# GpSimd waits that follow from another wait are left out, in the index DMAs and three normalisations

### What is the reference?

```python
x = x + quantise(gn(x))     # argmin over 1024 codes of |x|^2 + |e|^2 - 2 x e, then take(e.T, index)
x = x + sigmoid(f g^T) h    # f, g, h: 1x1 products of gn(x), attention along each image row
x = x + gate(gn(x)) * gn(x) # gate = sigmoid of softmax(x0 x1) weighted x2, over all 4096 positions
x = x + layernorm(linear attention(gn(x)))   # qkv with 4 heads of 32, then w_out
```

### What does the change do?

Five kinds of `wait_ge` of GpSimd are taken out: 512 ahead of the gathers, 128 ahead of the subtractions of layer 0, 128 and 96 ahead of those of layer 1, and 128 ahead of those of layer 3, 992 in all. ScalarE waits on the same counts before it writes `n_hi` or `o_hi`, and GpSimd still waits for that write. Ahead of a gather the wait for VectorE's index stays. No arithmetic, buffer or order of instructions changes.

```diff
 def l0_norm(im, g, part):
     if part < 3:
         return
-    pool.wait_ge(*l0_scored.room(im, 2 * (g * GT + GT) - 1, 4 * GT))
     pool.wait_ge(*l0_hi.after(im, g))
     nc.gpsimd.tensor_tensor(n_lo[:, g % 2, :, :], n_x[:, g % 2, :, :], n_hi[:, g % 2, :, :],
                             ALU.subtract).then_inc(l0_lo.sem, 1)

 def index(im, t):
     g, u = t // GT, t % GT
-    pool.wait_ge(*l0_turned.room(im, t // 2, 4))
     pool.wait_ge(*l0_indexed.after(im, t))
     nc.gpsimd.indirect_dma_start(
...
 def l1_norm(im, g):
-    pool.wait_ge(*l1_hed.room(im, 2 * g + 1, 4))
     pool.wait_ge(*l1_hi.after(im, g))
-    if g > 1:
-        pool.wait_ge(*l1_fged.after(im, g - 2))
     nc.gpsimd.tensor_tensor(n_lo[:, g % 2, :, :], n_x[:, g % 2, :, :], n_hi[:, g % 2, :, :],
                             ALU.subtract).then_inc(l1_lo.sem, 1)
...
 def l3_norm(im, g):
-    pool.wait_ge(*l3_qved.room(im, g, 2))
     pool.wait_ge(*l3_hi.after(im, g))
     nc.gpsimd.tensor_tensor(o_lo[:, g % 2, :, :], o_x[g % 2], o_hi[:, g % 2, :, :],
                             ALU.subtract).then_inc(l3_lo.sem, 1)
```

### What does the profiler show before the change?

One profiled execution on the slowest core, in us unless ns is written; L12 is line 12 of the kernel. 1 busy time (PEld: TensorE's weight loads), 2 busy tenths in 40 slices (PEclk: granted clock), 3 DMA queues, 4 the chain that ended last, 5 costly groups with the idle time before them and its releaser, 6 DMA issues.

```text
span 5508.2 us, 111689 instructions
## 1 busy us (share of the span) xinstructions
PE 5155.3 (94%) x42984; PEld 2694.4 (49%) x42984; DVE 4393.6 (80%) x9218; ACT 4042.8 (73%) x6279; POOL 1977.0 (36%) x1594
## 2 busy tenths in 40 slices
PE   7799999999999999999999999999999999999986
PEld 3436455364543646445363553645446464453624
DVE  8478787887878888787887978788788887978836
ACT  1477878678786877877678786787868778786785
POOL 4225152342423435243352423424244351433403
PEclk9899999999999999999999999999999999999988
DMA  2010201102021020211102021020210102011000
GB/s 75 29 37 11 77 25 63 36 12 76 19 70 31 25 66 13 74 28 45 51 7 79 22 66 35 21 66 17 70 32 32 60 11 76 26 62 36 12 31 32
DMA packets 167982, 227.98 MB, mean 41 GB/s; under 512 B 13792, under 2 KB 146656, under 8 KB 167456
## 3 DMA queue, kind: packets, MB, share of 16 engines
q1 hardware_dynamic: 142880, 153.70, 8.6%
q0 software_dynamic: 24576, 67.14, 4.3%
HBM read 153.55 MB, written 67.24 MB: 40 GB/s over the span
## 4 chain that ended last, share of the span: by engine, by line
PE 72%; DVE 12%; ACT 7%; issue 5%; DMA 1%; POOL 1%; DVEq 0%; SPq 0%; ACTq 0%; POOLq 0%
PE PS L1256 36%; PE PS L1433 13%; PE PS L1424 6%; PE PS L1367 3%; PE PS L1532 2%; DVE work L910 2%; PE PS L1290 2%; ACT big L629 2%; PE PS L1314 2%; DVE idx L916 1%; DMA quant_H<-emb_t,idx 1%; PE PS L1333 1%; ACT n_x L557 1%; DVE stats L892 1%; PE PS L1382 1%
## 5 line engine op out<-in xcount | busy, mean ns | idle before, releaser
L629 ACT ACTIVATE big<-PS 128x1024 f32<-128x1024 f32 x1216 | 1209.1, 1027 | 404.5 <-PE PS L1424 370.3
L443 POOL DMA_INDIRECT quant_H<-emb_t,idx x512 | 521.6, 1019 | 929.0 <-DVE idx L916 768.4
L1256 PE MATMUL PS<-e_hi,n_hi 128*128 128x512 f16 x2048 | 781.1, 381 | 16.7 <-DVE m L910 8.6
L1256 PE MATMUL PS<-e_lo,n_hi 128*128 128x512 f16 x2048 | 778.0, 380 | 0.0
L1256 PE MATMUL PS<-e_hi,n_lo 128*128 128x512 f16 x2048 | 777.7, 380 | 0.0
L629 ACT ACTIVATE soft<-PS 128x1024 f32<-128x1024 f32 x576 | 577.8, 1030 | 262.8 <-PE PS L1424 260.5
L1433 PE MATMUL PS<-big,w 128*4 128x512 f32 x4864 | 688.5, 653 | 0.0
L892 DVE BATCH_NORM_STATS2 stats<-XT 128x6 f32<-128x512 f32 x1024 | 652.9, 683 | 11.0 <-POOL XT L459 1.2
L916 DVE FIND_INDEX8 idx<-m,work 128x8 uint32<-128x1024 f32 x512 | 624.3, 1219 | 0.0
L1424 PE MATMUL PS<-rhs,lhs 12*128 12x512 bf16 x3584 | 527.8, 408 | 71.4 <-ACT big L629 36.7
L501 POOL TENSOR_TENSOR rstd<-rstd,mhalf 128x4 f32<-128x4 f32 x128 | 132.0, 1031 | 1138.3 <-DVE rstd L1107 1138.3
(11 more groups left out here) (214 smaller groups left out, 10994.9 us busy)
## 6 DMA issues: line engine op xcount, KB each, us to landing
xin<-x SPq DMA_DIRECT2D x128, 512.0 KB, 4.3
out<-yout SPq DMA_DIRECT2D x128, 512.0 KB, 3.0
o_both<-rows_d SPq DMA_DIRECT2D x32, 512.0 KB, 7.0
quant_H<-emb_t,idx POOLq DMA_INDIRECT x512, 2.8
XT<-emb SPq DMA_DIRECT2D x1, 1024.0 KB, 5.9
rows_d<-n_hi SPq DMA_DIRECT2D x32, 4.0 KB
XT<-wh SPq DMA_DIRECT2D x1, 256.0 KB, 5.5
XT<-wqv SPq DMA_DIRECT2D x1, 256.0 KB, 5.7
```

The lines of the kernel that those rows point to most:

```text
L443: nc.gpsimd.indirect_dma_start(quant[:, g % 2, u, :], None, emb_t, bass.IndirectOffsetOnAxis(ap=idx[:, t % (2 * GT), 0:1], axis=0),).then_ ...
L629: nc.scalar.activation(E[h % 3][:, z * 1024:(z + 1) * 1024], bank(2 * z, 2), ACT.Exp).then_inc(exped.sem, 1)
L1256: ins = mm(dst, a, b, start=first and j == 0, stop=last and j == 2)
```

### How fast was the old version?

| | |
|---|---|
| time, median of 3 runs | 5507.18 us (5506.09 to 5510.48) |
| the profiled execution: its own time, its span | 5509.96 us, 5508.2 us |
| TensorE matmul busy | 5155.3 us (94%) |
| VectorE busy | 4393.6 us (80%) |
| ScalarE busy | 4042.8 us (73%) |
| GpSimd busy | 1977.0 us (36%), 1594 instructions |
| granted TensorE clock, mean | 0.957 |
| chain that ended last | TensorE 72%, VectorE 12%, ScalarE 7%, issue 5%, DMA 1%, GpSimd 1% |

### What was predicted before the run?

TensorE, busy for 94% of the span, was taken to bound the kernel. Savings of 0.02 to 0.03 us on each of 40 waits, about 1 us, put the time at 5506 us, 5500 to 5512 us with 8 chances in 10.

### What happened to the run time?

The kernel needs nearly the same time, 0.41% less.

| | before | after |
|---|---|---|
| time, median of 7 runs each | 5510.48 us (5506.09 to 5521.66) | 5489.81 us (5483.77 to 5498.06) |
| span of the profiled execution | 5508.2 us | 5486.7 us |
| TensorE, VectorE, ScalarE, GpSimd busy | 5155.3, 4393.6, 4042.8, 1977.0 us | 5145.1, 4387.6, 4039.1, 1964.1 us |
| instructions | 111689 | 110793 |
| granted clock, mean | 0.957 | 0.959 |

The ratio is 0.9959, interval 0.9947 to 0.9971: faster by 0.41%, some 22 us, outside the predicted range. There are 896 instructions fewer and not 992, as the two semaphores of a layer 1 subtraction beyond the first shared one instruction.

What follows compares the result with a forecast made beforehand.

Steps and rivals of the forecast that it cites:

- The removed waits follow from those that stay: GpSimd's gathers and subtractions: none may start at an earlier event than before, so only the handling of waits can be saved.
- The handling of a wait costs at most 0.16 us: Gap on GpSimd from a subtraction's end (2007.89) to the next gather (2008.05); 40 x 0.16 is 6.4 us at most, 0.12%.
- The 0.77 us between the last index and its gather: After an image's last index, VectorE ends at 2100.29 and the gather starts at 2101.06; this delay lies behind both waits.
- Only waits that TensorE shows for gathers and low halves count: TensorE's 40 waits: 21 gathers, 17 layer 3 halves, one each in layers 0 and 1; 0.02 to 0.03 us each.
- A third of the 0.77 us on the 16 last gathers: Last gather of each image: if the removed wait cost a third of its delay, 4 us back, no more than 0.1%.
- A shifted start may lower the granted clock: Shifted GpSimd steps change TensorE's load; clock falls from 0.957 by 0.003, 16 us, 5523 us; slower by over 0.2%: 0.04.

### Why was the prediction wrong?

The kernel became faster by 0.41% (ratio 0.9959, 0.9947 to 0.9971). The main cause is that the wait for VectorE's index now rides on the gather itself and no longer on a semaphore instruction ahead of it. The gather starts 0.27 us after its index ends, where it took 0.77 us. The number of waits does not matter: with all 992 waits kept and only their written order turned round, input first, the ratio was 0.9953 (0.9936 to 0.9970), with the same 0.27 us. Part of that ratio goes with a higher granted clock (0.9582 on average against 0.9555): at equal clock that kernel is shorter by 18.5 us, or 0.34%, by an estimate from 63 executions of five kernels.

Point by point:

- *The removed waits follow from those that stay, so nothing is released by an earlier event.* This held. Every gather still starts behind its own index. But a start behind the same event can come sooner, and did.
- *The handling of a wait costs at most 0.16 us.* This step failed. It was read from a gather that stood behind a subtraction, with its index long there. Such a gap is short however the waits are built, and is still 0.16 us after the change. In the row that was read, the semaphore instruction had passed 2.0 us before the subtraction ended, so the gather's handling was done by then. In the case that counts, where the index comes last and GpSimd is idle, the price of having two waits was 0.50 us.
- *The 0.77 us between the last index and its gather lie behind both waits and so stay.* This step failed, and it is the one that mattered. The row was the right one, and it was taken as a fixed delay of the gather. The removed wait had indeed passed long before, but since it was written first it held the place on the gather, and the late one was pushed into an instruction of its own. The trace of the kernel before had that instruction, 512 times, with the line of the index wait. It passed 0.05 us after the index, and the other 0.72 us lay between it and the start of the gather. The medians for a subtraction of layer 3 are 0.143 us with the late wait ahead of it and 0.077 us with it on board.
- *Only waits that TensorE shows for gathers and low halves count, 40 of them, at 0.02 to 0.03 us each, 1 us in all.* As a map this was good, and the price was the term that was sized wrong. Those for gathers fell from 21 to 3, those for layer 3's halves from 17 to 4. Sixteen of the 21 are the last gather of an image, and the change of these sixteen alone gave a ratio of 0.9980 (0.9969 to 0.9991). The sum with the right size would have been 16 x 0.50 = 8.0 us for the last gathers and 16 x 0.19 = 3.0 us for layer 3 (its three places of 0.067, 0.065 and 0.056 us per image), together 11 us and 5496 us.
- *A third of the 0.77 us on the 16 last gathers would give 4 us.* It was two thirds. What that estimate left out is that gathers in mid-search count at times, above all three of four that stall (they started 3.35 us after their index before and 1.75 us after the change): with all gathers changed the searches were 14.6 us shorter, with only the last ones 11.3 us.
- *A shifted start may lower the granted clock, by 0.003 for 16 us.* It did not fall: 0.9572 in the profiled execution before, 0.9585 after. But the clock can't be left out of the sum. Over 63 executions of five kernels 0.001 of granted clock goes with 2.9 us, about half of what was reckoned, so by this estimate 4 of the 21.5 us between the two profiled executions go with it.

The 0.50 us are measured, not what they consist of. The trace of the kernel before places them behind the semaphore instruction: 0.72 us from its end to the start of the gather, where the whole distance with the index wait on the gather is 0.27 us. The Trainium skill, on the page Perfetto Trace Analysis, § DMA Instruction — SWDGE (GPSIMD), draws the sequencer as decoding such a DMA and pushing it into a wait queue ahead of its semaphores, and being free then. By that, a late wait on the DMA leaves decode and push done when the index comes, and a late wait in an instruction ahead of it leaves both still to do. The 0.27 and 0.77 us fit that, and so do the 2.0 us above; no run here tells decode from push.

Of the 21.5 us between the two profiled spans 15.7 lie in the searches and 3.0 in layer 3; the other 2.8 us are spread over the rest. Of the searches' 15.7 us the earlier start of the 16 last gathers makes 8.0 and the stalled ones 3.3. Two last gathers also landed at another pace: from start to turn that of image 10 (counted from 0) took 1.29 us less and that of image 5 took 0.54 us more, 0.8 us together. Another 1.7 us in image 10 is the clock: from 3350.2 to 3353.6 us of the kernel before, right after TensorE had stood idle for 1.95 us for the stalled gather, the granted clock was 0.50, the lower level of 1.2 GHz, and eight matmuls of the scores started 0.43 us apart. In the changed kernel TensorE had stood idle for 0.34 us there, the clock was 1.00, the level of 2.4 GHz, and they started 0.22 us apart. With only the last gathers changed TensorE had stood idle for 1.92 us in the same place and the clock was 1.00 all the same, so the stall alone doesn't set it. The 4 us that go with the clock by the estimate above would hold these 1.7 us and most of the 2.8 us outside. The last 1.9 us of the searches aren't placed.

### What carries over to other kernels?

Where an instruction of GpSimd has several waits, write the one that is satisfied last first, so that it rides on the instruction, and leave out those that follow from it. The runs show this for gathers and subtractions of GpSimd; other engines weren't tried. Look for semaphore instructions ahead of a costly one, and compare the releaser's end with the start of the instruction, for both the idle and the queued case: an idle gap of 0.77 us behind a releaser, where the same engine elsewhere starts 0.14 us behind one, is a question and not a constant. On one engine's chain a wait that "has long passed" can still set the price of the one that hasn't. And before a difference of some tenths of a per cent is put down to a change, compare executions at equal granted clock: the kernel before, with no edit, ranged over 32 us along with its clock.

### What did the runs show of the hardware?

Four of the 512 gathers stall, always the same ones: numbers 114, 220, 326 and 432, which are 106 apart. With the index wait in an instruction ahead they started 3.35 us after their index, in the kernel before and in both experiments that kept it so for them; with the wait on the gather 1.75 us, in the changed kernel and in the other two. In the kernel before, the semaphore instruction passed 0.05 us after the index here too, and 3.30 us lay between it and the gather, where others have 0.72 us. The number of instructions in between doesn't move them, so they go with the count of gathers. What happens every 106 gathers isn't shown by these traces, nor why the stall shrinks by 1.6 us where others gain 0.5.
